# Last normalization of a graph network kernel written into the residual buffer by ACT and POOL, transposed through four PSUM banks, with POOL's row additions between its fetches

**Trace summary.** The page is one execution under the profiler, slowest core; times in us unless marked ns, Lnnn a source line. Parts: engine busy times, 40 slices in busy tenths (PEclk is TensorE's granted clock), DMA queues, the critical chain, the costliest instruction groups (busy, mean ns, idle before and its releaser), DMA issues.

```text
span 619.7 us, 16699 instructions
## 1 busy us (share of the span) xinstructions
PE 484.6 (78%) x4565; PEld 391.1 (63%) x4566; DVE 420.2 (68%) x1055; ACT 416.6 (67%) x796; POOL 297.0 (48%) x269
## 2 busy tenths in 40 slices
PE   0199687036999999999967999635279999999990
PEld 0199666014666666666646877523169999899990
DVE  3658777927777777777774799978734446556465
ACT  4189677424888888888887888368424477675764
POOL 4545266505788888888862566546400111110100
PEclk9999855577999999999998999855569999999996
DMA  8524600055457476565500000000000001001013
GB/s 243 152 86 108 189 2 0 1 184 193 139 174 232 145 196 213 166 222 161 205 1 1 2 0 0 0 0 0 1 1 1 2 1 51 17 24 43 0 52 85
DMA packets 46464, 51.01 MB, mean 82 GB/s; under 512 B 5106, under 2 KB 28002, under 8 KB 46434
## 3 DMA queue, kind: packets, MB, share of 16 engines
q1 hardware_dynamic: 45504, 50.35, 26.4%
q10 hardware_dynamic: 932, 0.33, 0.3%
HBM read 45.96 MB, written 4.72 MB: 82 GB/s over the span
## 4 chain that ended last, share of the span: by engine, by line
PE 66%; DVE 14%; issue 7%; ACT 5%; DMA 4%; DVEq 1%; POOL 1%; SPq 1%; ACTq 0%; POOLq 0%
PE PS L1225 31%; PE PS L1340 14%; PE PS L1503 5%; PE PS L1252 3%; DMA X<-in_x 3%; DVE stats L783 3%; PE PS L1457 3%; PE PS L1292 2%; PE PS L1260 2%; ACT XN L491 2%; DVE frac L1004 2%; PE PS L1232 1%; DMA adj_in<-gate_rows 1%; DVE XN L799 1%; ACT adjT L712 1%
## 5 line engine op out<-in xcount | busy, mean ns | idle before, releaser
L593 ACT ACTIVATE PS<-PS,cols 128x512 f32<-128x512 f32 x128 | 84.7, 662 | 40.5 <-PE PS L1225 33.8
L1340 PE MATMUL PS<-w2h,hh 128*128 128x128 f16 x512 | 96.8, 225 | 15.1 <-POOL hl L422 14.8
L1340 PE MATMUL PS<-w2l,hh 128*128 128x128 f16 x512 | 96.2, 224 | 0.0
L1340 PE MATMUL PS<-w2h,hl 128*128 128x128 f16 x512 | 96.1, 224 | 0.0
L422 POOL TENSOR_TENSOR hl<-XN,hh 128x512 f16<-128x512 f32 x64 | 77.3, 1209 | 34.7 <-ACT hh L599 33.8
L422 POOL TENSOR_TENSOR hl<-ZT,hh 128x512 f16<-128x512 f32 x64 | 74.1, 1158 | 24.0 <-ACT hh L599 20.2
L1340 PEld LDWEIGHTS PS<-w2h,hh 128*128 128x128 f16 x512 | 51.4, 100 | 54.0 <-POOL hl L422 33.6
L491 ACT ACTIVATE XN<-X,nmr,rstd 128x128 f32 (+1 forms) x188 | 78.6, 484 | 7.0 <-DVE adjT L1057 3.7
L701 ACT ACTIVATE adj_in<-PS 128x512 f32<-128x512 f32 x64 | 38.2, 597 | 61.9 <-PE PS L1225 61.9
L457 POOL COPY hh<-XTh 128x512 f16 x16 | 9.9, 619 | 124.6 <-PE PS L1225 124.6
L1225 PE MATMUL PS<-raw,hT 128*128 x512 | 67.9, 276 | 1.1 <-issue 1.1
(11 more groups left out here) (253 smaller groups left out, 1330.8 us busy)
## 6 DMA issues: line engine op xcount, KB each, us to landing
adj_in<-gate_rows SPq DMA_DIRECT2D x8, 1024.0 KB, 8.3
hT<-gate_rows SPq DMA_DIRECT2D x8, 1024.0 KB, 7.0
raw<-gate_rows SPq DMA_DIRECT2D x8, 1024.0 KB, 9.0
spread<-gate_rows SPq DMA_DIRECT2D x8, 1024.0 KB, 6.7
adj_in<-in_adj SPq DMA_DIRECT2D x16, 256.0 KB, 2.6
out_dram<-X SPq DMA_DIRECT2D x16, 256.0 KB, 2.3
raw<-in_L_ffn_w SPq DMA_DIRECT2D x2, 512.0 KB, 5.0
raw<-in_L_ffn_W SPq DMA_DIRECT2D x1, 1024.0 KB, 8.7
```

The source lines that it names most:

```text
L593: act.activation(bank(gated_banks[k % 4]), bank(k % 2), ACT.Gelu, bias=cols[:, B + E + k % E:B + E + k % E + 1], scale=1.0 / WS).then_inc( ...
L1340: ins = pe.matmul(o, a[:, k % 4, s], c[:, w], start=(k == 0 and j == 0 and i == 0), stop=False, skip_group_check=True)
```

**Old kernel.**

| what | value |
|---|---|
| time, median of 3 | 619.26 us |
| profiled execution: its time, its span | 621.52 us, 619.7 us |
| busy share of the span: PE, DVE, ACT, POOL | 78%, 68%, 67%, 48% |
| first normalization of the stage starts | 407.35 us |
| last `XTl` of the stage ends (L1061, 441.22 + 0.67) | 441.89 us |
| first matmul of the fourth layer starts (L1225) | 455.30 us |
| PE busy from 465 to 603 us | 136.80 of 138.00 us |
| DVE's copies XN to adjT (L1057), 128x512 f32 | 14 of a mean of 421 ns, 2 of 560 ns |
| DVE's normalizations (L799), one tile 128x128 f32 | mean of 339 to 342 ns |
| POOL's additions of beta (L384), 128x512 f32 | x16, 20.5 us, mean 1281 ns |

**Computes.**

```python
# x: [B=64, N=128, D=128] f32; adj: [64, 128, 128]; all masks are ones
x = x + adj @ (layernorm(x) @ W0) + b0                       # graph layer 0
x = x + moe8_top2_per_token(layernorm(x))                    # 8 experts, width 128 (adds its own input)
x = x + attention_over_adj(layernorm(x))                     # graph layer 1
x4 = layernorm(x)                                            # the last normalization: this case
route = top2(softmax(... mean(x4, axis=1) @ Wr + br))        # two of 8 experts per batch row b
y = sum over the two experts of gelu(x4 @ W1[e] + b1[e]) @ W2[e] + b2[e]      # width 256
out = x + (layernorm(y + x4) * gamma + beta)
```

**Patch.** ACT normalizes tiles 0 and 1 of each group and POOL tiles 2 and 3, both straight into `adjT`; PE transposes from `adjT`, and bank 4 + g % 4 takes the group. DVE's tile, DVE's copy and their semaphores (`n4_dve`, `n4_kept`) are gone. ACT runs two groups of normalizations ahead of the high part, and the banks have four credits. PE's and POOL's loops over the groups are written out. POOL's additions of `beta`, which ran during this stage, now each follow a fetch; the first fetch waits until POOL has normalized all groups.

```diff
--- before.py
+++ after.py
@@ -247,11 +247,10 @@
         u_saved = count("u_saved", 2)
         x3_ready = count("x3_ready", 2)
         n4_act = count("n4_act")
-        n4_dve = count("n4_dve")
-        n4_turned = count("n4_turned", 2)
-        n4_kept = count("n4_kept", 2)
+        n4_pool = sem("n4_pool")
+        n4_turned = count("n4_turned", 4)
         n4h_saved = count("n4h_saved")
-        n4l_saved = count("n4l_saved", 2)
+        n4l_saved = count("n4l_saved", 4)
         route_pe = sem("route_pe")
         route_dve = sem("route_dve")
         route_act = sem("route_act")
@@ -442,13 +441,14 @@
             residual(G - 2, 0)
             residual(G - 1, 1)
 
-            g_.wait_ge(late_loaded, LATE)
-            with g_.Fori(0, G // 2) as it:
-                for p in range(2):
-                    g = it * 2 + p
-                    n4_act.wait(g_, g + 1)
-                    n4_dve.wait(g_, g + 1)
-                    add_row(g, bet).then_inc(xb_ready.sem, 1)
+            g_.wait_ge(ln_ready, 5)
+            for g in range(G):
+                for j in (2, 3):
+                    b = g * T + j
+                    ins = g_.tensor_scalar(tile(adjT, b), tile(X, b), rstd[:, b:b + 1], nmr[:, b:b + 1],
+                                           ALU.mult, ALU.add)
+                ins.then_inc(n4_pool, 1)
+
 
             def fetch(g, p):
                 n4l_saved.wait(g_, g + 1)
@@ -457,9 +457,13 @@
                     ins = g_.tensor_copy(dst[:, p, :], tile(src, g, 1, GW))
                 ins.then_inc(x_fetched.sem, 1)
 
+            g_.wait_ge(late_loaded, LATE)
+            g_.wait_ge(n4_pool, G)
             with g_.Fori(0, G // 2) as it:
                 for p in range(2):
-                    fetch(it * 2 + p, p)
+                    g = it * 2 + p
+                    fetch(g, p)
+                    add_row(g, bet).then_inc(xb_ready.sem, 1)
 
 
         @block.scalar
@@ -668,23 +672,27 @@
             sqrt(5)
             act.wait_ge(ln_ready, 5)
 
-            def n4_norm(g, p):
-                n4_turned.wait(act, g - 1)
-                n4_kept.wait(act, g - 1)
-                norm(XN[:, p, :], g, n4_act, (0, 1, 2))
+            def n4_norm(g):
+                for j in (0, 1):
+                    b = g * T + j
+                    ins = act.activation(tile(adjT, b), tile(X, b), ACT.Identity, bias=nmr[:, bass.ds(b, 1)],
+                                         scale=rstd[:, bass.ds(b, 1)])
+                ins.then_inc(n4_act.sem, 1)
 
             def n4_high(g, p):
                 n4_turned.wait(act, g + 1)
-                act.activation(tile(XTh, g, 1, GW), bank(6 + p), ACT.Copy).then_inc(n4h_saved.sem, 1)
-
-            n4_norm(0, 0)
-            with act.Fori(0, G // 2 - 1) as it:
-                for p in range(2):
-                    n4_norm(it * 2 + (p + 1), 1 - p)
-                    n4_high(it * 2 + p, p)
-            n4_norm(G - 1, 1)
-            n4_high(G - 2, 0)
-            n4_high(G - 1, 1)
+                act.activation(tile(XTh, g, 1, GW), bank(4 + p), ACT.Copy).then_inc(n4h_saved.sem, 1)
+
+            n4_norm(0)
+            n4_norm(1)
+            with act.Fori(0, G // 4 - 1) as it:
+                for p in range(4):
+                    n4_norm(it * 4 + (p + 2))
+                    n4_high(it * 4 + p, p)
+            for p in range(4):
+                if p < 2:
+                    n4_norm(G - 2 + p)
+                n4_high(G - 4 + p, p)
 
 
             act.wait_ge(route_dve, 2)
@@ -1046,29 +1054,16 @@
             finish_stats(5)
 
 
-            def n4_norm(g, p):
-                n4_turned.wait(dve, g - 1)
-                n4_kept.wait(dve, g - 1)
-                norm(g, p, n4_dve, (3,))
-
             def n4_low(g, p):
-                n4_act.wait(dve, g + 1)
-                n4_dve.wait(dve, g + 1)
-                dve.tensor_scalar(tile(adjT, g, 1, GW), XN[:, p, :], 1.0, None, ALU.mult).then_inc(n4_kept.sem, 1)
                 n4h_saved.wait(dve, g + 1)
-                dve.tensor_reduce(xsum[:, bass.ds(g * T, T)], bank(6 + p).rearrange("p (t n) -> p t n", t=T),
+                dve.tensor_reduce(xsum[:, bass.ds(g * T, T)], bank(4 + p).rearrange("p (t n) -> p t n", t=T),
                                   AX.X, ALU.add)
-                dve.tensor_tensor(tile(XTl, g, 1, GW), bank(6 + p), tile(XTh, g, 1, GW),
+                dve.tensor_tensor(tile(XTl, g, 1, GW), bank(4 + p), tile(XTh, g, 1, GW),
                                   ALU.subtract).then_inc(n4l_saved.sem, 1)
 
-            n4_norm(0, 0)
-            with dve.Fori(0, G // 2 - 1) as it:
-                for p in range(2):
-                    n4_norm(it * 2 + (p + 1), 1 - p)
-                    n4_low(it * 2 + p, p)
-            n4_norm(G - 1, 1)
-            n4_low(G - 2, 0)
-            n4_low(G - 1, 1)
+            with dve.Fori(0, G // 4) as it:
+                for p in range(4):
+                    n4_low(it * 4 + p, p)
             n4l_saved.wait(dve, G)
             dve.sem_inc(route_dve, 1)
 
@@ -1447,15 +1442,13 @@
 
             last_read.wait(pe, G)
             u_saved.wait(pe, G)
-            with pe.Fori(0, G // 2) as it:
-                for p in range(2):
-                    g = it * 2 + p
-                    n4_act.wait(pe, g + 1)
-                    n4_dve.wait(pe, g + 1)
-                    n4l_saved.wait(pe, g - 1)
-                    for j in range(T):
-                        ins = pe.transpose(bank(6 + p)[:, j * N:(j + 1) * N], XN[:, p, j * D:(j + 1) * D], ident[:, :])
-                    ins.then_inc(n4_turned.sem, 1)
+            for g in range(G):
+                n4_act.wait(pe, g + 1)
+                pe.wait_ge(n4_pool, g + 1)
+                n4l_saved.wait(pe, g - 3)
+                for j in range(T):
+                    ins = pe.transpose(bank(4 + g % 4)[:, j * N:(j + 1) * N], tile(adjT, g * T + j), ident[:, :])
+                ins.then_inc(n4_turned.sem, 1)
 
 
             pe.wait_ge(route_dve, 1)
```

**Forecast.** A ring through DVE's copy bounded the normalization stage; then ACT would: 16 x 1.35 = 21.6 us, plus 1.3 and 1.9, is 24.8 instead of 34.6 us, 9.8 less. From 619.26 us this gave 609.4 us, range 607.0 to 614.5.

**Effect.** The kernel now needs 1.6% less time.

The changed kernel takes 609.38 us (median of 4 runs, 608.87 to 610.92) against 618.78 us for the kernel before on the same chip (median of 4, 618.15 to 622.47). The ratio is 0.984, with a 95% interval of 0.9804 to 0.9876: it is faster by 1.6%. The predicted time was 609.4 us, reached from 619.26 us for the kernel before; so a saving of 9.8 us was forecast and 9.4 us were measured.

The account below looks back on a forecast made before the run.

Parts of the forecast that it names:

- a saving of 9.8 us: Last normalization stage: 24.8 instead of 34.6 us, with nothing counted for beta's additions, the routing or the granted clock.
- a ring through DVE's copy: Normalization stage before: PE waits for ACT, ACT for DVE's copy out of the two-deep buffer; 2.03 us a group.
- ACT would set the pace: Changed normalization stage: two normalizations of 0.39 us and a high part of 0.57 make 1.35 us a group.
- What was added for start and end: Changed normalization stage: 1.3 us for DVE's last group and an estimated 1.9 us for the start and hand-offs.
- DVE was given 1.29 us a group: Changed normalization stage: DVE's work per group, 0.61 + 0.68 us, below ACT's 1.35 us.
- POOL would need some 0.9 us a group: Changed normalization stage: 0.36 us a tile plus an estimated 0.1 us of start, so POOL is not the limit.
- The way to a slower kernel: Normalization stage: POOL takes about 1 us a tile, keeps the old 2.0 us a group; unhidden additions cost more: 620 us.
- the additions of beta cost nothing in the fourth layer: Fourth layer: POOL's moved additions were counted as nothing, since PE is the limit and POOL mostly idle there.
- the granted clock would change nothing: Granted clock: counted as nothing, since it is at 0.50 (1.2 of 2.4 GHz) in the normalization stage already.

**Why the prediction was right.**

The prediction named 609.4 us and 609.38 were measured. It had the bound of the stage and the engine that takes over right, but three of its terms missed: the stage gave 1.6 us more than was forecast, and two things that were counted as nothing took 1.04 and 0.73 us back. That they nearly cancel is luck.

The main cause: in the stage that normalizes 16 groups of four tiles, the kernel before was held by a ring, in which ACT could normalize a group into a two-deep buffer only after DVE had copied an older group out of it. It took 2.03 us a group with no engine full; the wait shows in this line of its timeline:

```profile
429.08 1.26 ACT L491 ACTIVATE XN<-X,nmr,rstd 128x128 f32 x3 [0.54 <-DVE adjT L1057]
```

DVE had little slack in this ring: it was idle for some 0.4 us in two groups, and its own work took about 1.8 of the 2.03 us a group. So it mattered that DVE lost work, and not only that a wait went. The change opens the ring (straight write into the residual buffer, without DVE's copy), takes DVE's tile out of the loop, and gives four PSUM banks. ACT then sets the pace, at 1.25 us a group, and the stage fell from 34.54 to 23.13 us. Runs show the parts: with the straight write alone the stage took 31.47 us; with four banks alone 34.19 us; with the whole change but two banks 29.39 us; with the whole change but a third tile left on ACT 29.13 us. So the parts are not additive: each opens one limit, and the next takes over. The two-bank kernel took 616.01 us, the three-tile one 616.35 us, the one with the straight write alone 616.92 us, where the kernel before took 620.46 us on the same chip: each is 0.6 to 0.7% below it, while the whole change gives 1.6%. What the end of the wait and the end of the copy's work gave apart from each other was not measured.

Point by point:

- That a ring through DVE's copy and not one full engine bounded the stage: right in direction. Without the copy and its wait a group took 1.81 us, and four banks alone left 2.03 us. Behind the first ring a second one remained, in which PE waited for DVE's own tile; it went with that tile.
- That ACT would set the pace, at two normalizations of 0.39 us and a high part of 0.57 us, 1.35 us a group: right as to the engine, mis-sized as to the pace, 1.25 us. The high part was charged with its duration, 0.57 us, but ACT's next instruction starts 0.48 us after it starts, as the 0.39 us of a normalization were already a step and not its duration of 0.48 us. Over 16 groups this makes 1.6 us; the stage saved 11.4 us, not 9.8. What was added for start and end, 3.2 us, was right: 3.1 were measured. ACT with a third tile back took 1.63 us a group, which shows that it is ACT's steps that count. DVE was given 1.29 us a group by the same mixing of a step and a duration and needs 1.19, so it is only 0.06 us behind ACT.
- That POOL would need some 0.9 us a group and not bound the stage: right, 0.87 us, with 0.43 us a tile. The way to a slower kernel (1 us a tile) did not come about.
- That the additions of beta cost nothing in the fourth layer, since PE is the limit there and POOL mostly idle: wrong. Half idle engines still met. In the changed kernel, two of POOL's additions run beside a multiplication by gamma on DVE, both operations with two inputs from SBUF. This is the second (timeline of the changed kernel, fourth layer):

```profile
552.02 1.27 POOL L383 TENSOR_TENSOR X<-X,bet 128x512 f32 x1
552.23 0.29 DVE L1148 TENSOR_TENSOR adjT<-PS,adjT 128x128 f32 x1 [0.47 <-PE PS L1220]
552.44 0.28 DVE L1152 BATCH_NORM_STATS2 stats<-adjT  x1
552.64 1.20 DVE L1176 TENSOR_TENSOR adjT<-adjT,gam 128x512 f32 x1
```

DVE's operation takes 1.20 us instead of 0.68. Two of PE's waits grow from 0.41 to 0.93 us, 1.04 us in all. With the additions left out, and with all of them kept but done before the first multiplication by gamma, both waits were back at 0.40 to 0.42 us. The kernels with two banks and with a third tile on ACT, which have the additions where the changed kernel has them, show two multiplications of 1.19 to 1.20 us and two waits of 0.92 to 0.94 us. So the meeting is the cause, and not the mere amount of POOL's work. By which step DVE's delay reaches PE is not shown: the trace names no releaser for these waits.

- That the granted clock would change nothing: not quite. It was 0.50 in the stage before and 0.57 after, where PE's transpositions were not the limit. But it also rises from 1.2 to 2.4 GHz early in the fourth layer, where PE is the limit. The first 10 us of that layer, before and after the change:

```profile
core 0: us, PE busy (x) PEld busy (x) DVE busy (x) ACT busy (x) POOL busy (x), PEclk, DMA share, GB/s
455.30:465.30 10.00, 10.00 (x75) 8.85 (x76) 2.95 (x9) 3.87 (x8) 1.17 (x2) 0.80 0.01 2
441.01:451.01 10.00, 10.00 (x68) 8.54 (x69) 2.90 (x9) 3.60 (x7) 1.69 (x3) 0.73 0.01 2
```

PE is busy throughout in both, after a routing in which it does little, but the mean granted clock is 0.80 before and 0.73 after. At half speed until the rise, this means that the rise came about 4.0 and 5.4 us into the layer, and up to the same matmul behind the rise 5.59 and 6.32 us passed, 0.73 us more. In the six experiments this time was between 5.45 and 6.35 us. What decides it was not tried.

So 11.4 us came from the stage and 1.6 us went in the fourth layer, of which 1.04 to the meeting with POOL and 0.73 to the clock, less 0.1 elsewhere. With 0.2 us from the routing and 0.16 us lost at the end, this makes 9.8 us between the two profiled executions from the stage on, and 9.4 us between the medians. The 9.8 us forecast as a plain saving of the stage came out as this difference. The forecast also started from 619.26 us, where the kernel before took 618.78 us beside the changed one; that the sum met the median to 0.1 us is chance.

**What to carry to other kernels.**

Draw the rings of a stage (who waits for whom until a buffer is free) before counting busy shares; when one is opened, work out the next one, since a part that gives almost nothing alone (four banks, 0.35 us of the stage) can be worth 6 us behind another. Charge an engine in a full loop with the step from start to start, not with an instruction's duration. When work moves to an idle engine, look at what runs beside it: POOL's additions cost 1.0 us beside a busy layer, and moved ahead of it 2.3 us, beside a serial chain of tiny operations with two inputs from SBUF.

**What the runs showed of the hardware.**

A DVE operation with two inputs from SBUF waited while a POOL addition with inputs from SBUF ran. With POOL's additions moved beside the routing, two 64x8 operations took 1.07 and 1.00 us instead of 0.16, and each ended within 0.1 us of the end of one of the additions, which follow each other each 1.2 us; the 128x512 multiplication took 1.20 us instead of 0.68. DVE's operations with one input from SBUF and one from PSUM (the low part, 0.68 us) and its 64x8 reductions, with one input (0.15 us), kept their times beside POOL. The Trainium skill, SBUF — State Buffer, section "SBUF: two separate sides", states that DVE and GpSimd share a pair of ports as an exclusive lock, held for a whole instruction, also against DVE operations with two SBUF inputs while GpSimd reads SBUF. By that rule, the traces agree: the small operations end when a whole addition of POOL has ended. The wait goes the other way too: in the changed kernel a copy of POOL's `fetch` took 1.07 us instead of 0.62 beside DVE's last addition of a group, with two inputs from SBUF. And one input is not always safe: in the kernel before, one of DVE's copies of 128x512 took 0.70 us instead of 0.42 beside such a copy of POOL's.

POOL's scaling and shifting of a 128x128 f32 tile with two operands by partition took 0.43 us a tile in a row, or 3.4 ns a column; the kernel before multiplies 1024 columns by a constant in 2.88 us, 2.8 ns a column.
